# Self-attention with the experts' front: another order of work on five engines, and a token factor of two steps for one of three

## The edit

Every engine's order within a turn is changed. On GpSimd `add_bias` and `disp_out` go ahead of `ln_pow`; on VectorE `maxes`, `ln_apply`, `comb_max`, `reciprocals` and `ln_stats` move. On TensorE the turn is cut at another place, and `turn_comb` goes ahead of `turn_tokens`. On ScalarE `comb_exp` and `disp_exp` go to the end of the turn. The token factor takes one maximum with a constant in place of an add-and-multiply and a maximum. The ring's bank 2 comes last.

```diff
 PE:
             def body(g, par, near):
+                if near(-3):
+                    turn_comb(g - 3)
+                if near(-2):
+                    turn_tokens(g - 2)
+                if near(0):
+                    scores(g)
+                if near(1, 2):
+                    turn_x(g + 1)
+                if near(-1):
+                    values(g - 1, 1 - par)
                 if near(1, 1):
                     project(g + 1)
+                if near(-4):
+                    turn_disp(g - 4)
                 if near(-1):
                     project_out(g - 1)
-                if near(-3):
-                    turn_comb(g - 3)
-                if near(-4):
-                    turn_disp(g - 4)
                 if near(-2):
                     logits(g - 2)
                 if near(-2):
 ...
                 if near(0):
                     turn_probs(g)
-                if near(-1):
-                    turn_tokens(g - 1)
-                if near(1):
-                    scores(g + 1)
-                if near(2, 2):
-                    turn_x(g + 2)
-                if near(0):
-                    values(g, par)
-            for g in range(-2, G + 4):
+            for g in range(-1, G + 4):
 ACT:
             def body(g, par, near):
+                if near(-1):
+                    probs_copy(g - 1)
+                if near(-2):
+                    tokens_copy(g - 2)
                 if near(1, 2):
                     norm_T(g + 1)
                 if near(-3):
-                    comb_exp(g - 3)
+                    comb_copy(g - 3)
                 if near(-1):
                     values_copy(g - 1)
                 if near(0):
                     exps(g)
-                if near(-3):
-                    disp_exp(g - 3)
-                if near(-3):
-                    comb_copy(g - 3)
                 if near(-4):
                     disp_copy(g - 4)
                 if near(0, 1):
                     value_blocks(g, par)
-                if near(0):
-                    probs_copy(g)
-                if near(-1):
-                    tokens_copy(g - 1)
+                if near(-3):
+                    disp_exp(g - 3)
+                if near(-2):
+                    comb_exp(g - 2)
 DVE:
                 if near(-1):
-                    differences(g - 1)
+                    maxes(g - 1)
                 if near(-4):
                     disp_differences(g - 4)
+                if near(-1):
+                    differences(g - 1)
+                if near(1, 2):
+                    ln_apply(dve, 1, g + 1)
                 if near(0, 1):
                     self_rotary(dve, g)
                 if near(-1):
                     sums(g - 1)
                 if near(-2):
                     update(g - 2)
-                if near(1, 2):
-                    ln_apply(dve, 1, g + 1)
+                if near(-1):
+                    reciprocals(g - 1)
                 if near(-2):
                     token_stats(g - 2)
-                if near(-1):
-                    reciprocals(g - 1)
+                if near(-3):
+                    comb_max(g - 3)
                 if near(-1):
                     normalise(g - 1)
                 if near(-4):
                     disp_sum(g - 4)
                 if near(-2):
                     tokens(g - 2)
+                if near(2, 2):
+                    ln_stats(dve, 1, g + 2)
                 if near(-4):
                     disp_rec(g - 4)
-                if near(2, 2):
-                    ln_stats(dve, 1, g + 2)
-                if near(-3):
-                    comb_max(g - 3)
                 if near(-3):
                     disp_max(g - 3)
-                if near(0):
-                    maxes(g)
 POOL, token_scale and body:
                 wait_apart(pool, (s["m_mv"], g + 1))
-                pool.tensor_scalar(m_fl[:], m_mv[:, 1:2], LN_EPS, 1e-24 / D, ALU.add, ALU.mult).then_inc(s["m_fl"], 1)
-                wait_apart(pool, (s["m_fl"], g + 1))
-                pool.tensor_scalar(m_cl[:], m_mv[:, 1:2], m_fl[:, 0:1], None, ALU.max).then_inc(s["m_clip"], 1)
+                pool.tensor_scalar(m_cl[:], m_mv[:, 1:2], LN_EPS * 1e-24 / D, None, ALU.max).then_inc(s["m_clip"], 1)
                 pool.wait_ge(s["m_clip"], g + 1)
                 pool.tensor_tensor(m_rn[:], m_cl[:], pow_half[:], ALU.pow).then_inc(s["m_rn"], 1)
             def body(g, par, near):
+                if near(0, 1):
+                    query_blocks(pool, g)
                 if near(-2):
                     token_scale(g - 2)
                 if near(0, 1):
                     key_blocks(pool, g)
+                if near(-1):
+                    add_bias(pool, 1, g - 1, r_s["bo"])
+                if near(-4):
+                    disp_out(g - 4)
                 if near(2, 2):
                     ln_pow(pool, 1, g + 2)
-                if near(-4):
-                    disp_out(g - 4)
-                if near(-1):
-                    add_bias(pool, 1, g - 1, r_s["bo"])
                 if near(1, 1):
                     self_rotate(pool, g + 1)
-                if near(1, 1):
-                    query_blocks(pool, g + 1)
 experts:
-        RING = bank[0:4] + [bank[6], KVB]
+        RING = [bank[0], bank[1], bank[3], bank[6], KVB, bank[2]]
```

More of the change, by code:

```diff
@@ L114, in perceiver @@
             s_qk_mm s_kr s_qk w_sum w_dif w_self s_v_mm  s_qbd s_kbd s_sc_mm s_max s_sub s_exp s_sum s_rec s_p s_vm
-            s_pt_mm s_pt_sb s_pv_mm s_ot s_out_mm se_ss se_rn se_sb se_mm seT_sb m_st m_mv m_fl m_rn m_xr m_xrT_mm
+            s_pt_mm s_pt_sb s_pv_mm s_ot s_out_mm se_ss se_rn se_sb se_mm seT_sb m_st m_mv m_rn m_xr m_xrT_mm
             m_xrT m_lg_mm m_lgT_mm m_xw_mm m_cmax m_c m_crec m_cT_mm m_cT m_dmax m_dsub m_dexp m_dsum m_drec
@@ L760, in perceiver @@
         m_st, m_mv = sb("m_st_sb", [P, 6]), sb("m_mv_sb", [P, 2])
-        m_fl, m_cl, m_rn = sb("m_fl_sb", [P, 1]), sb("m_cl", [P, 1]), sb("m_rn_sb", [P, 1])
+        m_cl, m_rn = sb("m_cl", [P, 1]), sb("m_rn_sb", [P, 1])
         se_ss, se_cl, se_rn = sb("se_ss_sb", [P, NK]), sb("se_cl", [P, NK]), sb("se_rn_sb", [P, NK])
```

## The computation

```python
# layer 2: rotary self-attention within each sequence, 16 heads of 8
qkv = layernorm(x) @ Wqkv + bqkv
q, k = q*cos + rotate_half(q)*sin, k*cos + rotate_half(k)*sin
probs = softmax(q @ k.T / sqrt(8));  x = x + (probs @ v) @ Wout + bout
# layer 3: soft mixture of 8 experts with 64 slots each
t = layernorm(x)
xn = t / max(norm(t), 1e-12) * sqrt(128) * gamma_x
logits   = einsum('bsd,etd->bset', xn, rms_norm(slot_embeds, gamma_slot))
dispatch = softmax(logits, over the 32 tokens);  combine = softmax(logits, over the 512 slots)
```

## Where the time went without the edit

| | |
|---|---|
| time, median of 3 runs | 973.91 us (972.68 to 974.02) |
| profiled execution: its own time, its span | 966.59 us, 964.7 us |
| TensorE, busy share of the span | 90% |
| ScalarE | 73% |
| VectorE | 66% |
| GpSimd | 43% |

### Its profile

One profiled execution on the slowest core, in us unless ns is written; L12 is line 12 of the kernel. 1 busy time (PEld: TensorE's weight loads), 2 busy tenths in 40 slices (PEclk: granted clock), 3 DMA queues, 4 the chain that ended last, 5 costly groups with the idle time before them and its releaser, 6 DMA issues. The chain is left out here.

```text
span 964.7 us, 27472 instructions
## 1 busy us (share of the span) xinstructions
PE 867.2 (90%) x8142; PEld 574.7 (60%) x8142; DVE 641.1 (66%) x1666; ACT 703.2 (73%) x2041; POOL 413.0 (43%) x837
## 2 busy tenths in 40 slices
PE   5999999999778888879999999899999999978465
PEld 4777777777556677633333333577777777745122
DVE  3787887878559898852222222577878778768685
ACT  3888888888326666657777777688888888833697
POOL 3554544644556777510000001345546446343684
PEclk9999999999789999999999999999999999965555
DMA  6111111111000000000000000111111111000001
GB/s 229 39 34 38 33 38 38 33 38 40 1 1 2 1 1 1 2 1 1 1 2 1 1 1 1 28 40 35 36 38 33 38 38 33 13 1 1 0 8 36
DMA packets 23528, 23.05 MB, mean 24 GB/s; under 512 B 2224, under 2 KB 22832, under 8 KB 23344
## 3 DMA queue, kind: packets, MB, share of 16 engines
q1 hardware_dynamic: 23472, 22.32, 7.7%
HBM read 21.26 MB, written 1.05 MB: 23 GB/s over the span
## 5 line engine op out<-in xcount | busy, mean ns | idle before, releaser
L450 ACT ACTIVATE probs<-scores_ps,neg_max 128x257 f32<-128x257 f32 x512 | 236.0, 474 | 28.6 <-DVE neg_max L529 28.4
L529 DVE TENSOR_REDUCE neg_max<-scores_ps 128x1 f32<-128x257 f32 x512 | 184.4, 417 | 43.5 <-PE scores_ps L286 43.4
L294 PE MATMUL bank<-cols_first,probs 128*128 128x128 f32 x1024 | 147.1, 276 | 0.4 <-DVE x_all L563 0.4
L294 PEld LDWEIGHTS bank<-cols_first,probs 128*128 128x128 f32 x1024 | 115.3, 141 | 18.4 <-issue 16.3
L1362 ACT ACTIVATE probs<-scores_ps 128x512 f32<-128x512 f32 x172 | 91.2, 603 | 31.5 <-PE scores_ps L1291 16.3
L286 PE MATMUL scores_ps<-kT,q_bd 32*128 32x257 f32 x1024 | 109.9, 428 | 2.9 <-ACT probs L450 0.8
L676 POOL TENSOR_TENSOR oH<-oT 128x256 f32<-128x256 f32 x32 | 23.3, 728 | 191.2 <-DVE oT L556 191.2
L450 ACT ACTIVATION_READ_ACCUMULATOR probs<-scores_ps,neg_max 128x1 f32 x512 | 104.1, 203 | 0.0
L224 POOL TENSOR_SCALAR veps<-mv 128x1 f32<-128x1 f32 x80 | 18.0, 225 | 195.0 <-DVE mv L218 194.9
L548 DVE COPY v_key<-bank 128x256 f32<-128x256 f32 x128 | 54.3, 424 | 43.9 <-PE bank L273 26.3
L649 POOL TENSOR_TENSOR ctxT<-ctxT,cols_first 128x256 f32<-128x256 f32 x128 | 76.9, 612 | 12.3 <-DMA ctxT<-in_ctx_main 12.3
(11 more groups left out here) (209 smaller groups left out, 1937.5 us busy)
## 6 DMA issues: line engine op xcount, KB each, us to landing
ctxT<-in_ctx_main SPq DMA_DIRECT2D x128, 128.0 KB, 2.0
cols_last<-in_cols_last SPq DMA_DIRECT2D x1, 1057.5 KB, 10.2
x_all<-in_x SPq DMA_DIRECT2D x1, 960.0 KB, 7.9
cols_moe<-in_cols_moe SPq DMA_DIRECT2D x1, 769.0 KB, 7.6
cols_self<-in_cols_self SPq DMA_DIRECT2D x1, 644.0 KB, 8.6
out_x<-x_all SPq DMA_DIRECT2D x1, 512.0 KB, 3.2
row_rest<-in_row_rest SPq DMA_DIRECT2D x1, 449.0 KB, 8.3
out_x<-x_all SPq DMA_DIRECT2D x1, 384.0 KB, 2.8
```

The costliest lines, as they stand in the source:

```text
L294: mm = pe.transpose(PTB[k][:, (c % 2 * KB + kb) * P:(c % 2 * KB + kb + 1) * P], probs[:, b, c, kb * P:(kb + 1) * P], ident[:])
L450: nc.scalar.activation(probs[:, b, c, :], bank[c][:, 0:KM + 1], ACT.Exp, bias=neg_max[:, b, c:c + 1], scale=1.0, accum_out=row_sum[:, b, c ...
L529: dve.tensor_reduce(neg_max[:, b, c:c + 1], bank[c][:, 0:KM + 1], AX.X, ALU.max, negate=True).then_inc(s["mx_sb"], 1)
```

## Measured

New time over old: 0.9965, so close to no change.

The changed kernel takes 965.9 us (median of 18 runs, 964.75 to 967.19). The kernel before, run 18 times, takes 968.65 us: 12 of these runs lie at 966.09 to 970.0 us, and six, the first three with their median of 973.91 among them, at 972.4 to 974.02. The ratio is 0.9965, with a 95% interval of 0.9951 to 0.9979: the change saves 2.75 us, some 3.4 us by the ratio.

The account below looks back on a forecast made before the run. VectorE, busy 18.19 of 20 us, was taken to set the pace; up to 1.3 us a turn, limited by TensorE and the loop to 0.8, over some 15 turns gave 12 us: 962 us, 955 to 970 at 8 in 10.

Parts of the forecast that it names:

- VectorE's idle 0.61 us for the token factor goes: VectorE's wait before the token rows' scaling: the factor is ready well before it is wanted, so 0.61 us go.
- The scaling, held by GpSimd's key blocks, falls from 1.05 us by most of 0.69: VectorE's scaling of token rows: key blocks start earlier, it meets their tail, and most of 0.69 us goes.
- VectorE sets the pace, so what it loses the turn loses; 8.3 us: Self-attention turns: VectorE, busy 18.19 of 20 us, sets the pace; turns of about 8.3 us, 0.8 us shorter.
- Some 15 turns share the gain: Self-attention stage: some 15 turns that hold a scaling each get 0.8 us shorter, 12 us together.
- Filling, draining and the ring give little: The stage's filling and draining turns and the ring's order should give little either way; no size given.
- The strongest way to the other side: Moved maximum delays `normalise`, the probabilities' transposes and scores: some 0.4 us a turn added, 980 us; slower 0.06.

Follow-up runs that it names:

- run 18: Not a label but part of "run 18 times": the kernel before, unchanged, measured in 18 runs, takes 968.65 us.

## Looking back

### Why the prediction was right in direction and wrong in its size

The change saves 2.75 us (968.65 to 965.9), where 12 us were forecast, from the 973.91 us then known to 962. That 965.9 lies inside the range of 955 to 970 is in good part luck: the kernel before, at the 968.65 us of more runs, lies inside it too. The main cause is two parts of opposite sign. The shorter token factor alone takes the kernel before to 962.51 us, about 6 us less, as the turn falls from 9.12 to 8.68 us; the new order alone makes it 972.2 us, and with either factor it costs 3.4 to 3.75 us, behind the turns.

- *VectorE's idle 0.61 us for the token factor goes.* It went: the scaling of the token rows has no wait ahead of it any more. But the factor is not ready well before it is wanted: GpSimd's power, the factor's last step, ends at 316.55 us, and the scaling starts at 316.64.
- *The scaling, held by GpSimd's key blocks, falls from 1.05 us by most of 0.69.* It did not: 1.00 us. VectorE's `normalise` now runs beside GpSimd's power and holds it (936 ns in the mean, 568 before), so the key blocks begin just as the scaling does. The order does not keep them apart.
- *VectorE sets the pace, so what it loses the turn loses; 8.3 us.* This is the step that failed. The turn fell from 9.12 to 8.76 us only. With the scaling alone freed, by its form with an accumulator that GpSimd does not hold (0.40 us in place of 1.00), the turn was 8.62 us and VectorE idled 0.59 us for the scores. An engine that is busy 18 of 20 us is not for that the one that sets the turn. The loop through the engines does; in the changed kernel it runs from rotary at 312.42 through rotate, query blocks, the factor's steps and key blocks to 317.57 to the scores from 317.87, then the next projection and the next rotary at 321.18. The prediction named this loop, and expected turns of 8.3 us without adding it up. In the loop, the change takes out a GpSimd step, 0.79 us from its start to the next one's, and puts back about 0.5 us, by which the power is now held: 0.3 us, against the 0.36 measured.
- *Some 15 turns share the gain.* They did: the stage up to the last token rows lasts 5.6 us less (153.3 to 147.7), 15 to 16 times 0.36.
- *Filling, draining and the ring give little.* For the ring that holds: with its old order the ratio to before is the same (0.9966 against 0.9965). For the drain, the last turns up to the last dispatch copy, it failed: it lasts 1.3 us longer, and the handover to the experts 1.6 us longer, which takes half of the 5.6 us back.
- *The strongest way to the other side*, a delayed `normalise` that holds up the probabilities' transposes and with them the scores, did not come with the change: TensorE waits 0.50 us for it, but then still 0.42 us for the scaled rows. It came where the power was left out of the changed kernel: GpSimd's key blocks then held `normalise` to 1.52 us, and the turn was 8.92 us. The loss of the change itself lay behind the turns, not in them.

Two readings of the kernel before bear on the step that failed. The first is of rotary (L1027), which began right behind VectorE's work before it, and 0.13 us after TensorE's projection (L818) had ended at 312.57; in the turns beside it 0.23. So VectorE came last in the loop there, but by no more than that.

```profile
311.41 1.16 PE L818 MATMUL scores_ps<-xnT,cols_self 128*128 128x128 f32 x8
...
312.11 0.68 DVE L1103 TENSOR_TENSOR pT<-scores_ps,d_max 128x512 f32<-128x512 f32 x1
...
312.70 0.68 DVE L1027 TENSOR_TENSOR qk_rot<-scores_ps,cols_self 128x512 f32<-128x512 f32 x1
```

The second is of the step that was taken out, where no `normalise` runs beside it: 0.36 us from its start to the next one's, as much as the turn lost. Within the turn it took 0.79 us, beside `normalise` (306.24 us on, with `normalise` from 306.00 to 306.82); with the step gone, the power stands there.

```profile
412.57 0.19 POOL L1188 TENSOR_SCALAR m_fl_sb<-m_mv_sb 128x1 f32<-128x1 f32 x1 [3.62 <-DVE m_mv_sb L1084]
...
412.93 0.29 POOL L1190 TENSOR_SCALAR m_cl<-m_mv_sb,m_fl_sb 128x1 f32<-128x1 f32 x1 [0.17 <-POOL m_fl_sb L1188]
```

The longer drain can be read from the traces. ScalarE now does the dispatch copy of a group ahead of the next group's dispatch exponentials. Timeline of the changed kernel in the drain:

```profile
416.05 0.69 DVE L1103 TENSOR_TENSOR pT<-scores_ps,d_max 128x512 f32<-128x512 f32 x1 [0.69 <-POOL pT_odd L1195]
416.85 0.63 PE L894 MATMUL scores_ps<-cols_first,pT_odd 128*128 128x128 f32 x4 [1.38 <-POOL pT_odd L1195]
417.51 0.59 ACT L990 COPY disp<-scores_ps 128x512 f32<-128x512 f32 x1 [1.43 <-PE scores_ps L894]
418.00 0.63 ACT L981 ACTIVATE pT<-pT 128x512 f32<-128x512 f32 x1
```

and of the kernel before, where the exponentials come first:

```profile
420.37 0.69 DVE L1103 TENSOR_TENSOR pT<-scores_ps,d_max 128x512 f32<-128x512 f32 x1
421.09 0.63 ACT L981 ACTIVATE pT<-pT 128x512 f32<-128x512 f32 x1 [0.84 <-DVE pT L1103]
...
422.10 0.59 ACT L990 COPY disp<-scores_ps 128x512 f32<-128x512 f32 x1
```

After, the exponentials begin 1.26 us after the differences end (416.74 to 418.00); before, 0.03 us. With GpSimd and TensorE waiting in this chain, TensorE was busy 1.49 of the 4 us from 414 on and not at all from 418 to 420, and its clock was at the lower level for 10.2 us in place of 3.4. The drain's own length by this order is read from the trace; no run put that one move back. The clock's share was tried: with idle transposes that keep TensorE busy in the drain the clock stayed at its upper level, the handover lasted 12.8 in place of 15.3 us, and the kernel 963.51 us.

One part stays open. Every profiled kernel with the new order, the one with the transposes too, also shows 3.4 to 10.2 us at the lower clock where the next attention begins (from 611 to 621 us on), and neither of the two with the old order does. From the handover to the end the new order takes 525.8 to 529.0 us, the old one 525.4 and 525.5. No run here says why.

### What to carry to other kernels

Add up the loop through all engines before believing that the fullest engine sets the turn: a step on GpSimd, two thirds busy in this stage, was worth about 0.4 us a turn, and a stall of 0.6 us on VectorE, which was over 90% busy, 0.14 us. When two things change at once, price them apart; here the shorter factor alone would have been worth twice the whole (about 6 us against 2.75). And look at the last turns of a pipelined stage, where order within an engine becomes waiting, and waiting of TensorE becomes a slower start of the next stage.

### What the hardware showed that was not expected

- A tiny GpSimd instruction is held as a large one is: the power on 128x1 values took 0.57 us by itself, and 1.03 to 1.10 us beside VectorE's product of two SBUF inputs. Held the other way, that product took 1.52 us in place of 0.68 beside GpSimd's key blocks. Moving one instruction moved the collision to another pair each time.
- The same scaling took 1.00 us in its plain form and 0.40 us (with 0.08 us for the accumulator's read) in the accumulating form, beside the same block.
- Added work made the kernel faster: 36 transposes without use, some 4.4 us of TensorE's time, saved 2.4 us.
